# Key tiles 0 and 3 of every four on row half 0, tiles 1 and 2 on half 1, and a lag ahead of the FFN output products

**Profile.** The page is one execution under the profiler, slowest core; times in us unless marked ns, Lnnn a source line. Parts: engine busy times, 40 slices in busy tenths (PEclk is TensorE's granted clock), DMA queues, the critical chain, the costliest instruction groups (busy, mean ns, idle before and its releaser), DMA issues.

```text
span 1835.9 us, 40861 instructions; the slowest of 8 cores (1823.9 to 1835.9 us)
## 1 busy us (share of the span) xinstructions
PE 1677.4 (91%) x16002; PEld 835.1 (45%) x16002; DVE 803.2 (44%) x1673; ACT 1291.7 (70%) x1738; POOL 495.5 (27%) x665
## 2 busy tenths in 40 slices
PE   3779999999899999999999999999999999999885
PEld 1334445445444445445444445545544444545542
DVE  2423535444374534354255534544346454433433
ACT  0235687888836688878945688778873768888883
POOL 0222324122142423113133422313114241313211
PEclk8889999999999999999999999999999999999987
DMA  7674545253263636244245734434226454323113
GB/s 148 116 140 117 122 124 111 58 134 82 56 167 94 169 84 151 56 122 102 45 124 117 176 78 131 117 90 116 50 82 163 139 121 124 83 53 110 45 33 128
DMA packets 332558, 196.22 MB, mean 107 GB/s; under 512 B 289295, under 2 KB 305679, under 8 KB 332368
## 3 DMA queue, kind: packets, MB, share of 16 engines
q1 hardware_dynamic: 326912, 184.64, 39.7%
q0 software_dynamic: 4656, 8.92, 3.3%
q10 hardware_dynamic: 800, 0.05, 0.0%
HBM read 85.00 MB, written 33.55 MB: 65 GB/s over the span
## 4 chain that ended last, share of the span: by engine, by line
PE 65%; ACT 10%; DVE 7%; SPq 6%; DMA 6%; issue 5%; POOL 1%; DVEq 0%; ACTq 0%; POOLq 0%
PE psS L671 21%; PE psF L671 20%; PE psS L702 12%; PE psO L725 11%; ACT s_probs L902 7%; SPq L651 3%; ACT s_ct L916 3%; DVE s_xln L853 2%; DVE s_st L839 2%; DMA s_xl<-x 1%; DMA s_xr<-x 1%; DMA s_xlnT<-s_xln 1%; DMA s_wv<-wv_r 1%; SPq L625 1%; PE psS L765 1%
## 5 line engine op out<-in xcount | busy, mean ns | idle before, releaser
L902 ACT ACTIVATE s_probs<-psS 128x1024 bf16<-128x1024 f32 (+2 forms) x1280 | 1065.6, 899 | 402.2 <-PE psS L702 398.3
L976 POOL TENSOR_TENSOR s_probs<-s_probs,s_tril 128x256 bf16<-128x256 bf16 x512 | 338.4, 680 | 1252.3 <-ACT s_probs L902 1251.9
L725 PEld LDWEIGHTS psO<-s_v,s_probs 128*128 128x128 bf16 x8704 | 351.4, 98 | 183.9 <-issue 40.1
L725 PE MATMUL psO<-s_v,s_probs 128*128 128x65 bf16 x8704 | 374.7, 194 | 26.2 <-DVE s_combn L828 20.2
L702 PE MATMUL psS<-s_qx,s_k 64*128 64x512 bf16 (+2 forms) x1392 | 357.1, 337 | 19.1 <-ACT s_probs L902 18.7
L702 PE MATMUL psS<-s_q,s_k 64*128 64x512 bf16 (+2 forms) x1392 | 357.1, 337 | 18.1 <-ACT s_probs L902 10.3
L671 PE MATMUL psF<-s_xlnT,s_wqk 128*128 128x512 bf16 x984 | 255.2, 388 | 27.9 <-DMA s_xlnT<-s_xln 25.4
L671 PE MATMUL psS<-s_xlnT,s_wqk 128*128 128x512 bf16 x1064 | 268.1, 384 | 4.0 <-DMA s_wqk<-wqk_p 4.0
L824 DVE RECIPROCAL s_rc<-psO 128x4 f32<-128x4 f32 (+1 forms) x272 | 47.1, 173 | 333.7 <-PE psO L725 332.4
L671 PEld LDWEIGHTS psS<-s_xlnT,s_wqk 128*128 128x128 bf16 x1064 | 95.2, 98 | 144.4 <-issue 48.3
L671 PEld LDWEIGHTS psF<-s_xlnT,s_wqk 128*128 128x128 bf16 x984 | 85.9, 99 | 163.0 <-issue 69.7
(11 more groups left out here) (71 smaller groups left out, 1024.4 us busy)
## 6 DMA issues: line engine op xcount, KB each, us to landing
s_xl<-x SPq DMA_DIRECT2D x64, 512.0 KB, 4.7
s_xr<-x SPq DMA_DIRECT2D x64, 512.0 KB, 5.3
out<-s_xr SPq DMA_DIRECT2D x62, 512.0 KB, 3.1
s_qx<-s_q SPq DMA_DIRECT2D x256, 64.0 KB, 2.0
s_k<-s_kst SPq DMA_DIRECT2D x512, 32.0 KB, 1.9
s_wqk<-wqk_p POOLq DMA_DIRECT2D x8, 512.0 KB, 7.8
s_ct<-s_combn SPq DMA_TRANSPOSE x136, 2.4
s_wv<-wv_r POOLq DMA_DIRECT2D x4, 512.0 KB, 7.1
```

What stands on the lines that cost most here:

```text
L725: mm = e.matmul(psO[:, k * 65:(k + 1) * 65], P[:, o:o + 128], s_v[:, (kt * NH + r.h) * 65:(kt * NH + r.h + 1) * 65], start=opening, stop=r ...
L902: w.on(e.activation(s_probs[(a % 2) * 2 + j][:, c0:c1], psS[:, o + c0:o + c1], AF.Exp, bias=0.0, scale=0.125), scored, 2 * a + j + 1).then ...
L976: w.on(e.tensor_tensor(dg, dg, tri, ALU.mult), expd, 2 * a + j + 1).then_inc(masked, 1)
```

**Timings so far.**

| | before |
|---|---|
| runs, us | 1837.25, 1960.96, 1835.16 (median 1837.25) |
| span of the profiled execution, slowest core, us | 1835.9 |
| spans of its eight cores, us | 1823.9 to 1835.9 |
| granted TensorE clock, both dies (median of cores) | 0.979 |
| TensorE busy | 1677.4 us, 91% |
| ScalarE busy | 1291.7 us, 70% |
| VectorE busy | 803.2 us, 44% |
| GpSimd busy | 495.5 us, 27% |

**Reference program.**

```python
qkv = (layernorm(x) @ attn_w.T + attn_b).reshape(b, n, 16, 192).transpose(0, 2, 1, 3)
q, k, v = split(qkv, 3, axis=-1)
scores = einsum('bhki,bhqi->bhkq', k, q) / 8
probs = softmax(where(mask, scores, -10000.0), axis=2)
x = x + einsum('bhkq,bhkl->bhql', probs, v).transpose(0, 2, 1, 3).reshape(b, n, 1024) @ out_w.T + out_b
h = layernorm(x)
s = h @ Win + bin_                                   # 64 features
g = einsum('btmh,mh->btm', relu(s[..., None] * W1 + b1), W2) + b2
x = x + g @ Wout + bout
```

**Patch.** The row half of a key tile goes by its place in a group of four, 0, 1, 1, 0, where it went 0, 1, 0, 1; score pieces and key copies follow. In the plan, the `WO` products now wait for 1.0 us of planned time after their `FC` in every stage, not only in the last ones, and the estimate for a head's last round is 0.523 where it was 0.576.

```diff
+HALF = (0, 1, 1, 0)
 # slots_of
         for k in range(0, past, 2):
-            out.append(Slot(((0, k, 0, 0, 512), (1, k + 1, 512, 0, 512)), 0, 1024, None))
+            a = HALF[k % 4]
+            out.append(Slot(((a, k, 512 * a, 0, 512), (1 - a, k + 1, 512 - 512 * a, 0, 512)), 0, 1024, None))
         out.append(Slot(((0, past, 0, 0, 512), (1, past + 1, 512, 128, 384)), 0, 896, (0, 512, 0)))
-        out.append(Slot(((0, past + 2, 256, 256, 256), (1, past + 3, 512, 384, 128)), 256, 640, (256, 256, 0)))
+        out.append(Slot(((1, past + 2, 256, 256, 256), (0, past + 3, 512, 384, 128)), 256, 640, (256, 256, 0)))
...
 # round_us
     if r.last:
-        return 0.576, 10 * 0.029, 1.20 + even * 0.642
+        return 0.523, 10 * 0.029, 1.20 + even * 0.642
 # plan, ready; LAGS = (("SC", "OP", 7.5), ("FC", "SC", 12.0), ("WO", "FC", 1.0))
-            for kind, after, lag in LAGS if i >= nst - 1 else ():
+            for kind, after, lag in LAGS if i >= nst - 1 else LAGS[2:]:
 # sync, the copies of a unit's keys
-                        src = s_kst[u % 2][:, :].rearrange("p (m e t) -> p m e t", m=2, e=2)
+                        src = s_kst[u % 2][:, :].rearrange("p (r t) -> p r t", r=4)
...
-                                            src[64 * hd:64 * hd + 64, :, par, :]).then_inc(k_in[u], 16)
+                                            src[64 * hd:64 * hd + 64, (slice(0, 4, 3), slice(1, 3))[par],
+                                                :]).then_inc(k_in[u], 16)
```

More of the change, by code:

```diff
@@ L57, in slots_of @@
     for k in range(0, past - past % 4, 4):
-        out.append(Slot(tuple((n % 2, k + n, 512 * (n % 2) + 256 * (n // 2), q, 256) for n in range(4)),
+        out.append(Slot(tuple((HALF[n], k + n, 512 * HALF[n] + 256 * (n // 2), q, 256) for n in range(4)),
                         0, 1024, None))
-    diag = ((0, past, 256, q, 256), (1, past + 1, 768 if past % 4 else 512, q + 128, 128))
     if past % 4:
-        out.append(Slot(((0, past - 2, 0, q, 256), (1, past - 1, 512, q, 256)) + diag, 0, 896, (0, 512, 256)))
+        out.append(Slot(((0, past - 2, 512, q, 256), (1, past - 1, 0, q, 256),
+                         (1, past, 256, q, 256), (0, past + 1, 768, q + 128, 128)), 0, 896, (0, 512, 256)))
     else:
-        out.append(Slot(diag, 256, 640, (256, 256, 0)))
+        out.append(Slot(((0, past, 256, q, 256), (1, past + 1, 512, q + 128, 128)), 256, 640, (256, 256, 0)))
     return out
```

**Predicted.** The prediction took TensorE to set the pace nearly everywhere. From 1837.25 us it subtracted 10 us for the row halves in last rounds and 8 us for the output products' waits, giving 1819 us, range 1806 to 1838.

**Effect.** The kernel now needs 0.69% less time.

| | before | after |
|---|---|---|
| runs, us | 1837.25, 1960.96, 1835.16, 1945.43 | 1822.96, 1819.08, 1825.34, 1824.61 |
| ratio to before, 95% interval | 1 | 0.9931 [0.9911, 0.9950] |
| span of the profiled execution, slowest core, us | 1835.9 | 1821.4 |
| mean of the eight cores' spans, us | 1829.2 | 1814.4 |
| TensorE busy, us | 1677.4 | 1668.6 |

It makes 0.0069 x 1837.25 = 12.7 us less, with an interval of 9 to 16 us.

What follows compares the result with a forecast made beforehand.

Steps and rivals of the forecast that it cites:

- the halves' term: Last rounds of heads: the new row-half order saves 13 us over 240 rounds, of which 10 were counted.
- TensorE bounds the kernel: Whole span: TensorE busy 91%, 65% of the chain of waits; time taken from its stream should shorten the span.
- A last round takes as long as its longer half: A head's last round: longer half falls from 768 to 640 columns, saving 0.055 us; full rounds were to stay unchanged.
- the loss that the prediction allowed for: Last rounds: some of 13 us lost where exponentials limit, with 28.9 us of waiting already there; 10 counted.
- The lag is worth 8 of the 11.5 us of waits: Output products: 13 waits for the feature product's evacuation, 11.5 us, nearly all go with a chain between; 8 us counted.
- bank waits: Waits behind `s_xr`, 11.5 us before: they may grow as everything behind the output products moves; no separate size given.
- nearly all: Output products: how many of the 13 waits for the feature product's evacuation, 11.5 us, would go.
- The two terms: Savings subtracted together from 1837.25 us: 10 us from last rounds' row halves, 8 us from output products' waits.
- The way to the other side: All 640 rounds: second pair starts apart, fourth product 0.093 us late; 60 us less the 18, 1879 us; 5 in 100.

**Why the prediction was right in kind and too high.**

The main cause, with its numbers: TensorE sets the pace, and the change takes time from its stream in two independent places. The new halves shorten the longer row half of each head's last round from 768 to 640 columns, 0.43 to 0.38 us in 181 of 217 rounds looked at; with the halves changed alone the kernel lost 8.3 us (ratio 0.9955). The lag takes 10.1 us of waits for the feature product's evacuation away; with the lag alone the kernel lost 8.4 us (ratio 0.9954). Measured together: 1823.78 us, ratio 0.9931 [0.9911, 0.9950], 12.7 us less; 1819 was forecast, 18 us less, with a range of 1806 to 1838. The step that failed is the size of the halves' term: of 10 us that were to reach the end, 7.8 did.

- **TensorE bounds the kernel, so what leaves its stream leaves the time.** Held in kind. TensorE was busy 91% of the span and the chain ran 65% through it. Over the sixteen stages between the first and the last evacuation of a feature product 15.2 us went.
- **A last round takes as long as its longer half, and 128 columns are 0.055 us.** Held, at 0.05 us, in rounds that run through without a wait. It was tested on its own: with the new halves and their order kept, but 128 unread columns added so that one half had 768 again, a last round took 0.43 us and the kernel the time of before (ratio 1.0001 [0.9987, 1.0015]). The place of the keys and the order of the halves are worth nothing by themselves.
- **Of 13 us from 240 last rounds, 10 would arrive, the rest being lost where exponentials limit.** This step failed. At 0.05 us the 240 rounds make 12 us, not 13. At the rounds themselves 10 us were saved: 27 of 217 rounds gained nothing, 25 of them because their second pair of products waits for an exponential, as before. So the loss that the prediction allowed for was already used up there. Then some 2 us more were given back behind the rounds, for which it had no term, and 7.8 arrived over the stages (8.3 by the ratio, whose interval of 5 to 12 us is too wide to decide this). The three stages of a sequence that repeat closely are sharper: there 2.01 us were saved at the rounds and 1.70 arrived. One such place was shown: where VectorE is in a run of its own work, 4.67 us long, that TensorE waits for, 0.05 us saved ahead of the wait made the wait 0.85 us instead of 0.79. In one stage of 132.4 us, 0.66 us were saved at the rounds and 0.46 left. Whether all the other stages lose it in such places was not counted.
- **The lag is worth 8 of the 11.5 us of waits.** Held: 8.4 us by the ratio, 7.4 us over the stages. The prediction expected bank waits to grow, and they did, elsewhere than it named: those behind `s_xr` on the bank it named shrank from 11.5 to 10.7 us, and new ones of 0.2 to 0.5 us came where output products now follow each other closely, 2.8 us in all behind `s_xr` and `s_kst`. That "nearly all" waits for `s_g` would go held too (11.5 to 1.4 us).
- **The two terms add.** They do over the stages: in three stages of a sequence that repeat closely, 1.70 us with the halves alone and 1.99 with the lag alone make 3.69, and 3.70 were measured with both. In whole executions 12.7 us stand against 8.3 + 8.4 = 16.7, which the intervals just allow; whether the slowest core loses part of the sum stays open.
- **The way to the other side: the pair with the halves exchanged starts apart, 60 us.** Didn't happen. In a full round the third product now follows one of its own half, yet it and the fourth start in the same 10 ns (701.60 both), and a full round takes 0.54 us in both kernels. A weight load of this pair starts at 701.55, while the first pair still streams through both halves, and before it was the same (701.84, with the next pair at 701.89). The Trainium skill, "TensorE: Matmul & The Clock Gate", section "Measured speedup vs the span model", counts some 4 ns of issue overhead for each further tile: the trace agrees, with pairs 0 to 10 ns apart. The Trainium skill, on the same page, section "The mechanism", has a weight load overlap running matmuls only where the row group differs; by that the third product's load would have had to wait for the second to end, and no such delay shows here (0.54 us, with or without the exchange), and the measurement decides.
- The new estimate of a last round, which the prediction didn't price, is worth nothing that can be measured in the whole: with it the ratio is 0.9931, without it 0.9937.

**What to carry to other kernels.**

Where products of different length share TensorE by row halves, add up the columns of each half between two full-width instructions, or up to a wait: the larger sum sets the time, so pair the longest with the shortest; padding one half back to its old sum shows whether that is the cause. When a product that needs another engine's evacuation stands directly behind its source, a chain in between takes the wait away, but look at what the moved products meet: here 2.8 of 10.9 us came back as waits for banks. A small saving on the bounding engine is worth its full size only as far as the next place where that engine waits for another one's run of work; laying two traces with one instruction order side by side shows those places to 0.01 us.

**What the runs showed of the hardware.**

Two products of 512 columns on different row halves that start together take 0.22 to 0.23 us to the next pair, in either order of the halves, where 512 columns at 2.4 GHz, the granted level there (1.00 of full speed), are 0.21 us. The time of a group of half-height products up to the next full-width one, where no wait lies in it, was the longer half's columns plus a constant: 768 columns 0.43 us, 640 columns 0.38, 1024 columns 0.54, so 0.05 us for 128 columns and 0.11 us on top of the 0.32, 0.27 and 0.43 us that those columns make at 2.4 GHz. A pair that starts alone behind a wait fits too: 256 columns 0.21 us, 384 columns 0.27. The first two stages of a sequence repeat to 0.03 us over the first three sequences and between the two runs with the halves alone, where the eight cores' whole spans differ by 12 to 20 us within one run (1823.9 to 1835.9 before, 1802.4 to 1822.1 with halves and lag at the old estimate); what is compared stage by stage is far sharper than what is compared by the time of the slowest core.
